# Weight preparation ahead of the attention loop in one block, and one exponential over two score banks

**Profiler page.** The page is one execution under the profiler, slowest core; times in us unless marked ns, Lnnn a source line. Parts: engine busy times, 40 slices in busy tenths (PEclk is TensorE's granted clock), DMA queues, the critical chain, the costliest instruction groups (busy, mean ns, idle before and its releaser), DMA issues.

```text
span 11209.9 us, 68742 instructions; the slowest of 8 cores (11163.2 to 11209.9 us)
## 1 busy us (share of the span) xinstructions
PE 2759.9 (25%) x10512; PEld 751.2 (7%) x10512; DVE 6019.5 (54%) x10042; ACT 3467.2 (31%) x5521; POOL 126.9 (1%) x254
## 2 busy tenths in 40 slices
PE   0021211222202041130234233433423432431112
PEld 0000000000000010000011000101100100110001
DVE  7645445454565736557543554454355455347775
ACT  0032422333313151331333334434333533521001
POOL 0000000000000000000000000000000000000000
PEclk9975655666656575675677667767766776765556
DMA  3621111101110010110112001111100110110001
GB/s 117 150 62 29 40 37 25 51 22 43 30 29 20 23 43 16 28 46 11 51 34 49 21 21 25 31 28 36 47 21 21 27 36 21 39 34 9 11 18 37
DMA packets 1011779, 403.05 MB, mean 36 GB/s; under 512 B 963232, under 2 KB 967328, under 8 KB 1006240
## 3 DMA queue, kind: packets, MB, share of 16 engines
q1 hardware_dynamic: 992288, 323.15, 13.0%
q0 software_dynamic: 19072, 75.51, 1.8%
HBM read 289.43 MB, written 75.50 MB: 33 GB/s over the span
## 4 chain that ended last, share of the span: by engine, by line
DVE 51%; ACT 23%; issue 11%; PE 8%; DMA 4%; DVEq 2%; ACTq 1%; SPq 0%; POOLq 0%; POOL 0%
ACT etA L609 9%; DVE qa L168 8%; DVE qb L168 7%; ACT etB L612 7%; DVE qd L167 5%; DVE qb L167 4%; PE ndA L629 2%; DVEq L141 2%; DVE qe L167 2%; PE megaA L597 2%; DMA out_fm<-ych 1%; PE ndB L633 1%; ACT qd L200 1%; ACT qb L185 1%; DVE qc L195 1%
## 5 line engine op out<-in xcount | busy, mean ns | idle before, releaser
L597 PE MATMUL megaA<-qfq,kch 64*128 64x512 bf16 x2048 | 815.9, 401 | 3110.1 <-DMA kch<-Kfm 3110.1
L609 ACT ACTIVATE etA<-megaA,cpool 128x512 bf16<-128x512 f32 x2048 | 1409.8, 688 | 312.2 <-PE megaB L602 259.5
L657 DVE RECIPROCAL Drec<-Dall 1x512 f32<-1x512 f32 x32 | 106.9, 3341 | 2570.0 <-ACT Dall L652 2570.0
L629 PE MATMUL ndA<-etA,vsl 128*65 128x512 bf16 x2048 | 797.6, 389 | 2642.2 <-ACT etB L612 997.7
L612 ACT ACTIVATE etB<-megaB,cpool 128x512 bf16<-128x512 f32 x2048 | 1397.9, 683 | 0.0
L168 DVE SCALAR_TENSOR_TENSOR qb<-qd,qb 128x512 f32<-128x512 f32 (+1 forms) x1190 | 820.6, 690 | 125.8 <-DVE qd L167 2.3
L602 PE MATMUL megaB<-qfq,kch 64*128 64x512 bf16 x2048 | 816.5, 402 | 0.0
L633 PE MATMUL ndB<-etB,vsl 128*65 128x512 bf16 x2048 | 798.6, 390 | 0.0
L486 PE MATMUL ffnps<-xq,w1t 128*128 128x512 bf16 x896 | 357.7, 566 | 1613.2 <-DVE qa L221 1383.5
L168 DVE SCALAR_TENSOR_TENSOR qa<-qb,qa 128x512 f32<-128x512 f32 (+1 forms) x972 | 666.6, 686 | 104.9 <-DVE qb L167 4.6
L226 ACT ACTIVATE qb<-qa 128x512 f32<-128x512 f32 x128 | 80.7, 631 | 1924.2 <-DVE qa L221 1924.2
(11 more groups left out here) (129 smaller groups left out, 4505.8 us busy)
## 6 DMA issues: line engine op xcount, KB each, us to landing
kch<-Kfm SPq DMA_DIRECT2D x32, 2048.0 KB, 9.6
vsl<-Xn SPq DMA_DIRECT2D x2048, 32.0 KB, 1.8
xbuf<-x_tok SPq DMA_DIRECT2D x64, 512.0 KB, 4.0
wbN<-w SPq DMA_DIRECT2D x64, 512.0 KB, 4.3
w1t<-w1qT SPq DMA_DIRECT2D x128, 256.0 KB, 3.1
w2t<-w2qT SPq DMA_DIRECT2D x32, 1024.0 KB, 8.0
Xn<-xnc POOLq DMA_DIRECT2D x64, 256.0 KB, 4.1
Kfm<-kch POOLq DMA_DIRECT2D x8, 2048.0 KB, 7.3
```

Of the source, the lines that this page charges most:

```text
L597: e.matmul(t["megaA"][kpar], t["kch"][par][0:64, kt * 128:(kt + 1) * 128], t["qf"][0:64, p * SW:(p + 1) * SW], start=True, stop=True, tile ...
L609: self.op("scalar", "act", lambda e, kpar=kpar: e.activation(t["etA"][kpar], t["megaA"][kpar], AF.Exp, bias=cp[:, 3:4], scale=1.0))
L629: pvpar=pvpar: e.matmul(t["ndA"], t["vsl"][pvpar][:, 0:65], t["etA"][pkpar], start=(pkt == 0), stop=(pkt == cfg.NKT - 1)))
```

**Timings so far.**

| What | Value |
|---|---|
| time before, median (range) | 11,197.25 us (11,195.7 to 11,202.66) |
| profiled execution: time, span | 11,211.45 us, 11,209.9 us |
| VectorE (DVE) busy | 6,019.5 us, 54% |
| ScalarE (ACT) busy | 3,467.2 us, 31% |
| TensorE (PE) matmuls busy | 2,759.9 us, 25% |
| DMA share in 40 slices, tenths | 3621111101110010110112001111100110110001 |
| chain that ended last | DVE 51%, ACT 23%, issue 11%, PE 8%, DMA 4% |
| exponentials L609 and L612 | 2,048 each, 688 and 683 ns mean |
| VectorE operations L168 and L167 in the quantizations | 686 to 692 ns and 424 to 427 ns mean |
| stores `w1qT<-stg`, `w2qT<-stg` | 32 each, 4.1 us and 2.4 us to landing |

**Computes.**

```python
def attn(x):
    xh = x.reshape(B, T, H, hd)
    xc = xh - jnp.mean(xh, axis=1, keepdims=True)
    corr = jax.nn.softmax(jnp.einsum('bthd,bThd->bhtT', xc, xc), axis=-1)
    return jnp.einsum('bhtT,bThd->bthd', corr, xh).reshape(B, T, D)

def ffn(x, w1, b1, w2, b2):
    h = q(jnp.einsum('bsd,hd->bsh', q(x, 4, 3), q(w1, 4, 3)) + q(b1, 4, 3), 5, 10)
    h = jax.nn.relu(h)
    y = q(jnp.einsum('bsh,dh->bsd', q(h, 4, 3), q(w2, 4, 3)) + q(b2, 4, 3), 5, 10)
    return jnp.where(keep, y / 0.8, 0)          # keep: a fixed dropout mask

x = x + attn(layernorm(x))
x = x + ffn(layernorm(x), w1, b1, w2, b2)
```

**Modification.** The preparation of both weight matrices is emitted in one block ahead of the attention loop. Quantizations there are 1,024 columns wide, with scratch in `attnN`, weights in the tiles of the residuals, and one output tile that lies in `hq`. The transposes take one staging tile each, 4096x128 for w1 and 1024x128 for w2, and each waits for the store of the one before. In the attention loop the two score matmuls write the halves of one tile of 128x1024 in PSUM, and one exponential reads it into one tile. The value tile `vsl` has four buffers for three. An identity matrix is loaded and not used.

```diff
-        def emit_prep_unit(u):
...
-        def pump_prep(kmax):
...
+        def w_prep(wsrc, nat, dst, nrow_tiles, ncols, stage, stage_sem):
+            if cfg.NCH * SW >= 4096:
+                WQ = 1024
+                wbufs = (t["attnN"][:, 0:WQ], t["attnN"][:, WQ:2 * WQ],
+                         t["attnN"][:, 2 * WQ:3 * WQ], t["attnN"][:, 3 * WQ:4 * WQ])
...
+            for j in range(nrow_tiles):
+                par = j % 2
+                wb = t["wbuf"][par][:, 0:ncols]
+                self.wait("sync", "dve", self.wbuf_done[par])
+                ldv = self.dma("sync", wb, wsrc[j * 128:(j + 1) * 128, :],
                                sem=f"l_wb{par}")
                 self.wait("vector", f"l_wb{par}", ldv)
                 self.wait("scalar", f"l_wb{par}", ldv)
+                self.wait("vector", "s_tr0", self.tr_store[0])
+                for sl in range(ncols // WQ):
+                    self.q43_tile(wb[:, sl * WQ:(sl + 1) * WQ],
+                                  t["wq"][:, sl * WQ:(sl + 1) * WQ], WQ, 3,
+                                  bufs=wbufs)
+                self.wbuf_done[par] = self.cnt["dve"]
+                self.wait("gpsimd", "dve", self.wbuf_done[par])
+                self.wait("gpsimd", "s_tr0", self.tr_store[0])
+                self.tr_store[0] = self.dma(
+                    "gpsimd", nat[j * 128:(j + 1) * 128, :],
+                    t["wq"][:, 0:ncols], sem="s_tr0")
+            nat_done = self.cnt["s_tr0"]
+            for ch in range(ncols // 128):
+                self.wait("sync", "s_tr0", nat_done)
+                self.wait("sync", "s_tr1", self.tr_store[1])
                 if self.on("sync"):
                     self.eng.dma_start_transpose(
+                        stage[:, 0:nrow_tiles * 128],
+                        nat[:, ch * 128:(ch + 1) * 128]
+                    ).then_inc(self.sems[stage_sem], 16)
+                sld = self.bump(stage_sem, 16)
+                self.wait("gpsimd", stage_sem, sld)
+                self.tr_store[1] = self.dma(
+                    "gpsimd", dst[ch * 128:(ch + 1) * 128, :],
+                    stage[:, 0:nrow_tiles * 128], sem="s_tr1")
+
+        w_prep(t["w1"], t["w1qn"], t["w1qT"], cfg.NHJ, cfg.D,
+               t["w2t"][0], "l_w20")
+        w_prep(t["w2"], t["w2qn"], t["w2qT"], cfg.NCH, cfg.HF,
+               t["w1t"][0], "l_w10")
+        p2_tr = [self.cnt["s_tr0"], self.cnt["s_tr1"]]
+        self.wait("vector", "s_tr0", p2_tr[0])
+        self.wait("vector", "s_tr1", p2_tr[1])
...
-                            vpar = kt % 3
+                            vpar = kt % 4
...
-                                     e.matmul(t["megaA"][kpar],
+                                     e.matmul(t["megaAB"][kpar][:, 0:SW],
...
-                                    e.matmul(t["megaB"][kpar],
+                                    e.matmul(t["megaAB"][kpar][:, SW:2 * SW],
...
                             self.op("scalar", "act", lambda e, kpar=kpar: e.activation(
-                                t["etA"][kpar], t["megaA"][kpar], AF.Exp,
-                                bias=cp[:, 3:4], scale=1.0))
-                            self.op("scalar", "act", lambda e, kpar=kpar: e.activation(
-                                t["etB"][kpar], t["megaB"][kpar], AF.Exp,
+                                t["etAB"][kpar], t["megaAB"][kpar], AF.Exp,
                                 bias=cp[:, 3:4], scale=1.0))
...
-                    pump_prep(10 if s == 0 else 8)
             else:
-                pump_prep(len(self.prep_q))
...
+        t["wq"] = t["hq"][:, 0:HF]
...
+            t["wbuf"] = [t["attnR"][:, 0:HF], t["sqch"][:, 0:HF]]
```

More of the change, by code:

```diff
@@ L94, in __init__ @@
         self.kch_free = [0, 0]
-        self.vsl_free = [0, 0, 0]
+        self.vsl_free = [0, 0, 0, 0]
         self.mega_freeA = [0, 0]
@@ L122, in __init__ @@
         self.hq_ready = 0
[L123 to L130, removed]
     def on(self, name):
@@ L303, in emit @@
         SW = cfg.SW
+        id_ld = self.dma("sync", t["ident"], t["identin"], sem="l_id")
         for j, val in enumerate(CPOOL_VALS):
@@ L307, in emit @@
                 cp[:, j:j + 1], val))
-        for par in range(3):
+        for par in range(4):
             self.op("gpsimd", "gp", lambda e, par=par: e.memset(
@@ L312, in emit @@
                 t["vsl"][par][:, 129:130], 1.0))
+        self.op("gpsimd", "gp", lambda e: e.memset(t["onesbf"], 1.0))
         self.op("gpsimd", "gp", lambda e: e.memset(t["onesf32"], 1.0))
@@ L317, in emit @@
             self.wait(en, "gp", gp_init)
+        self.wait("tensor", "l_id", id_ld)
         for tt in range(cfg.NTT):
@@ L385, in emit @@
         self.q43_tile(t["b2q"], t["b2q"], cfg.NCH, 3)
[L387 to L392, removed]
-        def emit_prep_unit(u):
[L395 to L402, removed]
+        def w_prep(wsrc, nat, dst, nrow_tiles, ncols, stage, stage_sem):
[3 more added lines that the diff above has]
+                         t["attnN"][:, 2 * WQ:3 * WQ], t["attnN"][:, 3 * WQ:4 * WQ])
+            else:
+                WQ = SW
+                wbufs = None
+            for j in range(nrow_tiles):
[3 more added lines that the diff above has]
+                ldv = self.dma("sync", wb, wsrc[j * 128:(j + 1) * 128, :],
                                sem=f"l_wb{par}")
@@ L471, in emit_ffn_unit @@
                 self.wait("sync", "pe", self.w1t_free[mpar])
-                self.wait("sync", "s_dst0", self.w1T[0])
-                self.wait("sync", "s_dst1", self.w1T[1])
                 w1_ld = self.dma(
@@ L507, in emit_ffn_unit @@
                 self.wait("sync", "pe", self.w2t_free[mpar])
-                self.wait("sync", "s_dst0", self.w2T[0])
-                self.wait("sync", "s_dst1", self.w2T[1])
                 w2_ld = self.dma(
@@ L562, in emit @@
                 resid = t["resid"][s % 2]
+                self.wait("sync", "s_tr0", p2_tr[0])
+                self.wait("sync", "s_tr1", p2_tr[1])
                 self.wait("sync", "s_kc0", p1_kc[0])
@@ L594, in emit @@
                             self.wait("tensor", "act", self.mega_freeA[kpar])
-                            self.wait("tensor", "act", self.mega_freeB[kpar])
                             self.opq("tensor", lambda e, p=p, kt=kt, kpar=kpar, par=par:
-                                     e.matmul(t["megaA"][kpar],
+                                     e.matmul(t["megaAB"][kpar][:, 0:SW],
                                               t["kch"][par][0:64, kt * 128:(kt + 1) * 128],
@@ L616, in emit @@
                             self.mega_freeA[kpar] = exp_act
-                            self.mega_freeB[kpar] = exp_act
                             cur = (kt, kpar, vpar, exp_act, ldvs)
@@ L629, in emit @@
                                      pvpar=pvpar: e.matmul(
-                                t["ndA"], t["vsl"][pvpar][:, 0:65], t["etA"][pkpar],
+                                t["ndA"], t["vsl"][pvpar][:, 0:65],
+                                t["etAB"][pkpar][:, 0:SW],
                                 start=(pkt == 0), stop=(pkt == cfg.NKT - 1)))
@@ L633, in emit @@
                                     pvpar=pvpar: e.matmul(
-                                t["ndB"], t["vsl"][pvpar][:, 65:130], t["etB"][pkpar],
+                                t["ndB"], t["vsl"][pvpar][:, 65:130],
+                                t["etAB"][pkpar][:, SW:2 * SW],
                                 start=(pkt == 0), stop=(pkt == cfg.NKT - 1)))
@@ L811, in build_program @@
         t["cpool"] = sb("cpool", [128, len(CPOOL_VALS)], F32)
+        t["ident"] = sb("ident", [128, 128], BF16)
+        t["onesbf"] = sb("onesbf", [1, 128], BF16)
         t["onesf32"] = sb("onesf32", [128, 1], F32)
@@ L830, in build_program @@
         vslh = [es.enter_context(nc.sbuf_tensor(f"vsl{i}", [128, 130], BF16))
-                for i in range(3)]
+                for i in range(4)]
         t["vsl"] = [h[:] for h in vslh]
@@ L834, in build_program @@
                      for h in vslh]
-        t["etA"] = [sb(f"etA{i}", [128, SW], BF16) for i in range(2)]
-        t["etB"] = [sb(f"etB{i}", [128, SW], BF16) for i in range(2)]
+        t["etAB"] = [sb(f"etAB{i}", [128, 2 * SW], BF16) for i in range(2)]
         t["attnN"] = sb("attnN", [128, cfg.NCH * SW], F32)
@@ L841, in build_program @@
         t["hq"] = sb("hq", [128, max(cfg.NHJ * SW, HF)], BF16)
-        t["wbN"] = [sb(f"wbN{i}", [128, D], F32) for i in range(2)]
-        t["stg"] = [sb(f"stg{i}", [128, 1024], BF16) for i in range(2)]
+        t["wq"] = t["hq"][:, 0:HF]
         dall = sb("Dall", [1, 2 * SW], F32)
@@ L864, in build_program @@
         t["resid"] = [t["attnR"], t["sqch"]]
[L866 to L869, removed]
+        if cfg.NCH * SW >= HF:
+            t["wbuf"] = [t["attnR"][:, 0:HF], t["sqch"][:, 0:HF]]
+        else:
+            t["wbuf"] = [sb(f"wbuf{i}", [128, HF], F32) for i in range(2)]
+        t["megaAB"] = [es.enter_context(
```

(4 more changed lines are left out.)

**After the run.** The kernel now needs 3.0% less time.

The kernel after takes 10,858.81 us (median of 8 runs, 10,850.69 to 10,876.18) against 11,197.03 us before: ratio 0.9696, 95% interval 0.9686 to 0.9707, or -338 us. The profiled execution took 10,859.69 us, its span 10,857.9 us.

A forecast was written before the change was run, and what follows sets the result against it. The prediction took one VectorE and ScalarE chain to bound weight preparation, and an exponential-matmul loop the attention. Its terms, -525 - 160 + 115 + 130 + 140 - 20 = -320 us, were put at -280 us: 10,920 us, range 10,720 to 11,090.

The forecast's parts named there:

- wider quantizations: Weight preparation: 64 quantizations of 128x1024 in place of 128 of 128x512, 8.2 us saved on each, -525 us.
- one exponential for two: Attention loop: a joined exponential of about 1.11 us for two taking 1.27 us, -160 us over 1,024 double iterations.
- the cost of gathering the weight preparation into a block: Preparation ahead of the attention loop: transposes, store waits and lost overlap, less loads, +365 us.
- transposes that stand alone: Block: transpose, store and issue in series, about 8.5 us x 32 for w2 and 18 us x 8 for w1, 415 us.
- waits on stores: Block: the single output tile makes VectorE wait for each store, about 130 us in all.
- lost overlap: VectorE tails that ran beside the next pair, 10 us at 14 places, are lost: +140 us.
- the transposes in the loop: Kernel before: transposes cost some 40 us a group of eight, 300 us that the change saves.
- loads: Loads at the head of each batch go: -20 us.
- The last step: Whole kernel: the sum of -320 us set to -280 us, since the transposes may be slower alone.
- The way to a slower kernel: Transposes and stores at 760 us, exponentials giving nothing, wide operations half their gain: about 11,530 us; slower had chance 0.07.

**Why the prediction was right, and which terms were off.**

The prediction was 10,920 us (-280 us), and 10,858.81 us (-338 us) were measured. It had three terms: wider quantizations, one exponential for two, and the cost of gathering the weight preparation into a block ahead of the attention. The main cause of the measured -338 us is the width of the quantizations. Going back from 1,024 to 512 columns in the kernel after costs 602 us, and going from 512 to 1,024 in the kernel before, with nothing else changed, saves 602 us. The joined exponential alone saves 143 us more. The block takes 402 us away again: with the block alone the kernel is slower than before, 11,603 us. The sum of the three runs is -602 - 143 + 402 = -343 us.

**Width.** The prediction put 8.2 us on each of 64 quantizations, -525 us, from operations 1,024 columns wide that the trace before had elsewhere. The trace after has 8.59 us (33.33 for 41.92), or -550 us; the one-input operations came out at 694 ns, as estimated. The two runs on width show 50 us more. In the block, part of this is that half-width quantizations also wait longer for the store of their row: the stores of w1's rows then come every 44.8 us, 2.9 us beyond the two quantizations where it was 2.35 us beyond the one, or some 17 us over 32 rows; the rest is open. In the loop, VectorE's work behind the last visit to ScalarE is longer (18.45 us for 11.5) and runs beside the next pair of heads. Preparation was emitted at 14 places, each behind a pair of heads; 11 of them hold quantizations, and at seven a quantization is the last unit. Pair by pair, the trace with wide quantizations in the loop gains 54 us beyond 8.59 us a quantization at these seven and 5 us at the other four. That fits the longer tail (7 x 6.9 = 49 us); no run changes the tail alone. The Trainium skill, on the page "VectorE: DVE Perf Modes", section on the errata of ops with an SBUF source, says that each instruction pays a fixed latency and that tiles of 512 elements or more spread it out. The trace agrees on the fixed part: 692 ns for 512 columns and 1,225 ns for 1,024 leave about 160 ns that do not shrink. At 512 columns it was still worth 602 us to halve the number of instructions.

**Exponential.** The prediction read a loop of exponential, value matmuls and score matmuls that passes once in two key tiles, and expected the joined operation to take 1.11 us and the loop 2.43 us instead of 2.59: -160 us. Measured are 1,111 ns, 2.44 us and, with this alone changed, -143 us. The page "ScalarE: Activation LUTs" of the Trainium skill, section on what ACT_TABLE_LOAD costs, gives about 280 ns plus 0.833 ns a column for an operation with a pointer bias, by which the estimate here is 1,133 ns; the trace's 1,111 ns is 2% under it. From the trace before to the trace after the attention's stripes gained 163 us, but 11 us of that were lost in the last stretch, behind the statistics of the fourth stripe; TensorE's waits for w2 tiles, over the whole kernel, grew from 135 to 290 us.

**The block.** The prediction charged it 415 us for transposes that stand alone, 130 us for waits on stores, 140 us for lost overlap, and credited 300 us for the transposes in the loop and 20 us for loads: +365 us. The run that has only the block shows +402 us. The parts were off, in ways that cancelled, and this is luck.

The transposes alone took 295 us in the kernel after (95 for w1 and 200 for w2), since a round of transpose and store took 6.0 us for w2 and about 11 us for w1, not 8.5 and 18. This is the term that was mis-sized most: for w2 the transpose landed in 3.1 us, not in the 3.9 us of the loop, and the store in 2.3 us, and the time for w1 was scaled up too far. The waits for stores came out as forecast. VectorE waited 150.3 us for 31 stores of w1 and 74.7 us for 7 of w2; at that line it waits some 2.5 us for ScalarE in any case, which leaves 73 and 57 us, together 130 us.

On the other side, the preparation in the loop cost only 2,770 us, that is 87 us beyond 128 x 20.96 us, where the prediction's terms imply 300 + 20 - 140 = 180 us. The trace before shows where the transposes cost time. In the second stripe every other place holds eight transposes and no quantization, and its pair takes no longer than an undisturbed one, 212.9 us. These are the marks behind four pairs in a row (timeline, VectorE); the first and the third step hold eight quantizations, the second holds eight transposes:

```profile
3456.84 3.34 DVE L657 RECIPROCAL Drec<-Dall 1x512 f32<-1x512 f32 x1 [76.41 <-ACT Dall L652]
...
4008.60 3.34 DVE L657 RECIPROCAL Drec<-Dall 1x512 f32<-1x512 f32 x1 [76.91 <-ACT Dall L652]
...
4222.26 3.34 DVE L657 RECIPROCAL Drec<-Dall 1x512 f32<-1x512 f32 x1 [74.49 <-ACT Dall L652]
...
4775.27 3.34 DVE L657 RECIPROCAL Drec<-Dall 1x512 f32<-1x512 f32 x1 [76.70 <-ACT Dall L652]
```

The step with the transposes takes 213.7 us. In the first stripe, where a pair takes some 98 us with the block alone, three places have transposes directly behind the quantizations whose stores they need, and cost 21, 37 and 25 us beyond the quantizations, nearly all of the 87 us; a fourth such place, at the end of the stripe, cost nothing. So the prediction's 40 us for each group of eight was too much. Its 140 us for lost overlap counted 14 places, where 11 hold a quantization.

These parts, 295 + 130 - 87 us, and 13 us for the loads ahead of the attention make 351 us. In the run with the block alone the narrow quantizations wait longer for the stores, 157 us in place of 130 by the same reckoning (there VectorE waits 1.6 us for ScalarE in any case). The rest of its 402 us was not traced.

**The last step was a step back.** The sum of the terms was -320 us; the prediction moved it to -280 us for fear that transposes alone would be slower. They were faster, and the sum was nearer to the measured -338 us than the number given. The way to a slower kernel was added up wrongly: by the prediction's own terms (half of 525 us gained, 460 us more for transposes, 130, 140 and -20 us) it ends at about 11,645 us, not at 11,530 us.

**The clock is no part of it.** The mean granted TensorE clock rises from 0.67 to 0.79, because the row of slices reads 9 in the first 14 slices, in eleven of which TensorE has nothing to do, where before it read 9 in the first two only. Score matmuls average 401 to 402 ns and value matmuls 389 to 390 ns in both traces.

Not isolated: the share of the fourth value buffer (some 0.7 us a pair in the attention, nothing net), and why TensorE's waits for w2 tiles grew. These stand at 155 us with the block alone and at 300 us when the joined exponential and the fourth buffer are added, but at 100 us with the joined exponential alone, which points at the buffer without showing it.

**What to carry to other kernels.**

Take a change apart before judging its direction: this one was faster by 338 us although its largest visible part, work moved out of the loop into a block, costs 402 us by itself. The wide quantization did not need the block; kept in the loop it alone reached 10,600 us. This chain of dependent VectorE operations paid a fixed cost with each instruction, so widening it gained 602 us both in the loop and in the block. The transposes had cost little in the loop wherever their inputs had long been stored; gathered into stretches of their own they took 295 us in which VectorE and ScalarE stood idle.

**What the runs showed of the hardware.**

- Dependent VectorE operations kept 0.1 us between them at either width; a quantization of 1,024 columns took 0.80 of the time of two of 512 (33.33 and 41.92 us).
- A transpose of 1024x128 landed in 3.1 us alone and 3.9 us in the loop; one of 4096x128, alone, took 6.0 us, about twice as long for four times the data.
- The stores of w2's rows (1,024 KB) took 10.2 to 10.8 us to land when a load of 2,048 KB (some 10 us) ran beside them, which is six of the eight, and 4.1 us each for the last two, which had no load beside them.
- Two exponentials of 1,024 columns back to back took 2.12 us together, and one alone 1.11 us: about 0.1 us of the second ran under the first.
